# The causal triangle of the score maxima, added by TensorE in place of VectorE

**Profile.** How to read it: one execution, slowest core, us unless ns; L and a number is a source line. 1 busy time by engine, 2 the same in 40 slices (tenths; PEclk the granted TensorE clock), 3 DMA queues, 4 the chain that set the end, 5 groups by cost and what they waited for, 6 DMA issues and landing times. The chain is left out here.

```text
span 5889.0 us, 69174 instructions
## 1 busy us (share of the span) xinstructions
PE 5275.3 (90%) x27886; PEld 1716.5 (29%) x27886; DVE 2752.2 (47%) x3206; ACT 3176.3 (54%) x3203; POOL 2217.9 (38%) x1113
## 2 busy tenths in 40 slices
PE   6869999999999999988989689999886788888889
PEld 2213333333333333333244311111342111111123
DVE  6664455454545453014541410000246999988723
ACT  3355545555555555521022389999224677777861
POOL 1108898989898899924634000000000000000000
PEclk7859999999999999999999799999896799999999
DMA  1000000000000000000000120000203000000010
GB/s 50 15 0 1 1 1 1 1 1 1 1 1 1 1 1 1 1 20 22 2 0 4 39 96 10 20 11 2 77 27 118 18 11 11 11 11 11 7 45 31
DMA packets 64432, 100.75 MB, mean 17 GB/s; under 512 B 9846, under 2 KB 49880, under 8 KB 62000
## 3 DMA queue, kind: packets, MB, share of 16 engines
q1 hardware_dynamic: 63906, 95.50, 4.8%
q10 hardware_dynamic: 206, 0.83, 0.0%
HBM read 70.85 MB, written 25.31 MB: 16 GB/s over the span
## 5 line engine op out<-in xcount | busy, mean ns | idle before, releaser
L2434 ACT ACTIVATE Pr<-ps,key_bias 128x1024 f32<-128x1024 f32 x816 | 892.8, 1114 | 1015.4 <-PE ps L2326 1013.4
L2522 DVE TENSOR_REDUCE red<-ps 128x2 f32<-128x1024 f32 (+1 forms) x767 | 907.6, 1185 | 959.8 <-PE ps L2311 954.5
L2580 POOL TENSOR_TENSOR Ps<-Ps,Pr 128x1024 f32<-128x1024 f32 x400 | 946.0, 2365 | 215.9 <-ACT Pr L2434 215.9
L2589 POOL TENSOR_TENSOR Ps<-Ps,Pr 128x1024 f32<-128x1024 f32 x400 | 947.7, 2369 | 0.0
L3207 DVE TENSOR_REDUCE red<-ps 128x1 f32<-128x512 f32 (+3 forms) x1024 | 877.4, 907 | 95.7 <-PE ps L3080 76.0
L3163 ACT ACTIVATE Pr<-ps 128x1024 f32<-128x1024 f32 x816 | 786.2, 1021 | 228.2 <-PE ps L3090 227.3
L2324 PE MATMUL ps<-Q,Kr 64*128 64x512 f32 x3264 | 841.9, 594 | 0.5 <-DVE red L2522 0.2
L2343 PE MATMUL ps<-Pr,Vc 128*64 128x512 f32 x3264 | 790.0, 605 | 0.0
L3337 ACT ACTIVATE Pr<-ps 128x2048 f32<-128x2048 f32 x467 | 726.5, 2029 | 3.4 <-PE ps L3300 3.3
L3080 PE MATMUL ps<-Kp,Q 52*128 52x512 bf16 (+1 forms) x1664 | 442.6, 412 | 170.6 <-DVE red L3207 124.9
L3103 PE MATMUL ps<-Pr,V 128*9 128x512 f32 x3264 | 436.1, 606 | 0.0
(11 more groups left out here) (578 smaller groups left out, 5219.0 us busy)
## 6 DMA issues: line engine op xcount, KB each, us to landing
L_dram_K<-parts SPq DMA_DIRECT2D x26, 384.0 KB, 3.2
Kp<-L_dram_K SPq DMA_DIRECT2D x14, 624.0 KB
L_dram_K<-parts SPq DMA_DIRECT2D x26, 256.0 KB, 2.9
wB<-L_ffn_shares SPq DMA_DIRECT2D x1, 6144.0 KB
w<-L_ffn_experts_w_dram SPq DMA_DIRECT2D x24, 256.0 KB
Kp<-L_dram_K SPq DMA_DIRECT2D x14, 416.0 KB
wB<-L_ffn_shares SPq DMA_DIRECT2D x1, 3584.0 KB, 12.7
ctx<-ctx_dram SPq DMA_DIRECT2D x13, 256.0 KB, 7.5
```

Source lines behind the costliest of these rows:

```text
L2434: nc.scalar.activation(Pr[:, t % 4, half].rearrange("p a n -> p (a n)"), ps[:, 2 * half:2 * half + 2, :].rearrange("p a n -> p (a n)"), AC ...
L2522: nc.vector.tensor_reduce(red[:, g // C % 2, q, :, g % C], ps[:, maxima_bank(g, s, steps, q):maxima_bank(g, s, steps, q) + 2, 0:ctx.keys_i ...
L2580: nc.gpsimd.tensor_tensor(into, into, src, ALU.add).then_inc(*summed0.up())
L2589: nc.gpsimd.tensor_tensor(into, into, src, ALU.add).then_inc(*summed1.up())
```

**Starting point.**

| what | before |
|---|---|
| time, median of 3 (lowest to highest) | 5889.34 us (5887.56 to 5891.16) |
| the profiled execution: its time, its span | 5890.79 us, 5889.0 us |
| TensorE busy, share of the span | 5275.3 us, 90% |
| VectorE busy | 2752.2 us, 47% |
| ScalarE busy | 3176.3 us, 54% |
| GpSimd busy | 2217.9 us, 38% |
| granted TensorE clock, mean of the span | 0.937 |

**Task.**

```python
q = _rope(einsum('kd,bsd->bsk', W_Q, x).reshape(B, S, 16, 8))   # k likewise; v without rope
scores = einsum('bhqd,bhkd->bhqk', q, k) * scale
causal = tril(ones((S, S), dtype=bool))
scores = where(causal[None, None], scores, -inf)
attn = softmax(scores, axis=-1)
out = einsum('bhqk,bhkd->bhqd', attn, v)
return einsum('dv,bsv->bsd', W_O, out.reshape(B, S, D))
```

**Modification.** In a maxima unit that holds the diagonal, each head's product no longer ends its accumulation in the bank. Behind the two products come two more matmuls, one for each bank, that add identity times triangle, both bf16, onto the last 128 columns. VectorE's addition and its semaphore are gone; VectorE reduces at once. A bf16 copy of the triangle is made among the constants at the start, by VectorE.

```diff
         def maxima(n, slot):
-            b, i, lo, width, pair, _ = maxima_units[n]
+            b, i, lo, width, pair, diagonal = maxima_units[n]
...
             for x in range(2):
                 a = 2 * pair + x
-                mm = nc.tensor.matmul(ps[:, 2 * slot + x, 0:width], lhsT=Q16[row_tile(a), g, i * 128:(i + 1) * 128], rhs=K16[row_tile(a), lo:lo + width], start=True, stop=True)
+                mm = nc.tensor.matmul(ps[:, 2 * slot + x, 0:width], lhsT=Q16[row_tile(a), g, i * 128:(i + 1) * 128], rhs=K16[row_tile(a), lo:lo + width], start=True, stop=not diagonal, skip_group_check=True)
+            if diagonal:
+                for x in range(2):
+                    mm = nc.tensor.matmul(ps[:, 2 * slot + x, width - 128:width], lhsT=k.consts.ident16[:], rhs=k.consts.below16[:], start=False, stop=True,
+                                          skip_group_check=True)
             mm.then_inc(*maxima_mm.up())
...
     def dve():
-        below = k.consts.below[:].unsqueeze(1).to_broadcast([128, 2, 128])
...
                 nc.vector.wait_ge(*maxima_mm.at(n + 1))
-                if diagonal:
-                    nc.vector.tensor_tensor(ps[:, banks, width - 128:width], ps[:, banks, width - 128:width], below, ALU.add).then_inc(*shaded.up())
-                    nc.vector.wait_ge(*shaded.at(diagonals_m.index(n) + 1))
...
         nc.vector.wait_ge(*made.at(2))
         nc.vector.tensor_copy(self.ident16[:], self.ident[:]).then_inc(*copied.up())
+        nc.vector.wait_ge(*made.at(3))
+        nc.vector.tensor_copy(self.below16[:], self.below[:]).then_inc(*copied.up())
```

More of the change, by code:

```diff
@@ L1373, in causal_attention @@
         "weights", "ones_set", "qk_mm", "rotating", "q_set", "q16_set", "k_set", "k16_set")
-    maxima_mm, shaded, reduced, negated, turned, rows_set, scored, exp_done, selected, weighed, out_copied, zeroed = k(
-        "maxima_mm", "shaded", "reduced", "negated", "turned", "rows_set", "scored", "exp_done", "selected", "weighed", "out_copied", "zeroed")
+    maxima_mm, reduced, negated, turned, rows_set, scored, exp_done, selected, weighed, out_copied, zeroed = k(
+        "maxima_mm", "reduced", "negated", "turned", "rows_set", "scored", "exp_done", "selected", "weighed", "out_copied", "zeroed")
     sums_mm, inverted, heads_mm, scaled, out_mm, x_added = k("sums_mm", "sums_inverted", "heads_mm", "scaled", "out_mm", "x_added")
@@ L1424, in causal_attention @@
             plan += [("scores", s_of[b][x]), ("scores", s_of[b][x + 1])]
-    diagonals_m = [n for n, u in enumerate(maxima_units) if u[5]]
     diagonals_s = [n for n, u in enumerate(score_units) if u[5]]
@@ L1596, in dve @@
             if kind == "maxima":
-                b, i, lo, width, pair, diagonal = maxima_units[n]
+                b, i, lo, width, pair, _ = maxima_units[n]
                 c, g = blocks[b]
                 nc.vector.wait_ge(*maxima_mm.at(n + 1))
-                if diagonal:
-                    nc.vector.tensor_tensor(ps[:, banks, width - 128:width], ps[:, banks, width - 128:width], below, ALU.add).then_inc(*shaded.up())
-                    nc.vector.wait_ge(*shaded.at(diagonals_m.index(n) + 1))
                 if c == 0:
@@ L3385, in __init__ @@
         self.ones, self.ones_col, self.ones16 = k.tile(stack, "ones", [1, 128]), k.tile(stack, "ones_col", [128, 1]), k.tile(stack, "ones16", [128, 16])
-        self.ident16 = k.tile(stack, "ident16", [128, 128], BF16)
+        self.ident16, self.below16 = k.tile(stack, "ident16", [128, 128], BF16), k.tile(stack, "below16", [128, 128], BF16)
         self.causal, self.below = k.tile(stack, "causal", [128, 128]), k.tile(stack, "below", [128, 128])
@@ L3399, in __init__ @@
         nc.gpsimd.affine_select(out=self.below[:], in_=self.below[:], compare_op=ALU.is_ge, fill=MASKED, base=0,
-                                pattern=[[-1, 128]], channel_multiplier=1)
+                                pattern=[[-1, 128]], channel_multiplier=1).then_inc(*made.up())
         nc.vector.wait_ge(*made.at(2))
         nc.vector.tensor_copy(self.ident16[:], self.ident[:]).then_inc(*copied.up())
+        nc.vector.wait_ge(*made.at(3))
+        nc.vector.tensor_copy(self.below16[:], self.below[:]).then_inc(*copied.up())
 def build(nc, io, counts, layers):
```

**Predicted.** No engine is saturated in the attention loop; TensorE and VectorE take turns, meeting at the slots. About 18 us of waiting gone less 6.5 us of matmuls gives 11.5 us, plus 1 us of clock: 5877 us, range 5862 to 5891 us.

**After the run.** Run time stayed within half a per cent, down by 0.46%.

| | before | after |
|---|---|---|
| time, median (lowest to highest, runs) | 5889.34 us (5883.63 to 5893.73, 5) | 5864.15 us (5860.79 to 5865.49, 5) |
| ratio of after to before, 95% interval | | 0.9954 (0.9942 to 0.9966) |
| the profiled execution: time, span | 5890.79, 5889.0 us | 5865.31, 5863.6 us |

What follows compares the result with a forecast made beforehand.

Steps and rivals of the forecast that it cites:

- TensorE's 27.5 us of waiting for VectorE's maxima: First layer's attention loop, three slots of scores: TensorE waits 27.5 us behind VectorE's maxima; about 18 us expected to go.
- the three rows that made the 27.5 us: Profile waits of TensorE for VectorE's maxima at the three slots of scores: 15.5, 6.7 and 5.3 us.
- The loop is at 56 to 250 us: The change acts only in the first layer's attention loop, about 56 to 250 us; the rest is untouched.
- The added matmuls cost 0.2 us a unit: Maxima units: 128 added bf16 matmuls at 0.1 us each, 13 us in all; about half falls into waits, 6.5 us counts.
- the two rows behind the 13 us: Nearest profiled matmuls: 32 bf16 of 32 rows, 2.2 us, 0.07 each; 64 full fp32, 16.1 us, 0.25 each.
- For all but the clock the sum is 11.5 us: Attention loop: about 18 us of waiting gone, less 6.5 us of added matmuls that counts, gains 11.5 us.
- Denser work may raise the clock a little, 1 us: Attention loop: TensorE's granted clock, 0.59 in 100-120 us and 0.91 in 200-220 us, may rise a little, 1 us.
- the range: Whole kernel time forecast at 5877 us, between 5862 and 5891 us.
- The bf16 copy of the triangle costs nothing: At the start: one small operation under the initial loads, expected to cost nothing.
- The rival: TensorE's order paces the loop; little of 27.5 us returns, products cost 19 us, near 5903 us; slower by over 0.2%: 0.1.

**Why the prediction was right in direction and half in size.**

The main cause of the 25 us is that VectorE's addition, 0.43 us in each of 64 maxima units, no longer lies between a product of TensorE and the release of its slot, the pair of PSUM banks that TensorE needs again three units later. With the addition taken away and no matmul put in its place the kernel took 5861.45 us against 5888.67 us, 27.2 us less; with the matmuls put in and the addition kept it took 5896.18 us, 7.5 us more. With the matmuls in and VectorE given the same work back behind the release it took 5870.06 us, so 18.6 us of the gain need only the shorter delay. The gain came on two ways of about equal size: TensorE stood still less, and TensorE's clock was higher.

"The loop" is here the stretch from the first maxima product to the last addition into X, 234.1 us before and 207.9 us after. Point by point:

- *No engine is saturated; TensorE and VectorE meet at the slots, and about 18 us of TensorE's 27.5 us of waiting for VectorE's maxima go.* It held, with a reservation. In the three rows that made the 27.5 us the waits fell to 8.6 us, 18.9 us less. But with the addition taken away and no matmul put in they fell by 10.1 us only, to 17.4 us, though that kernel was no slower; the rest of the 18.9 us is waiting that the added matmuls fill.
- *The loop is at 56 to 250 us.* It runs from 34 to 268 us. Left out were the first maxima, which have no scores beside them: with 8 of the 64 additions they took 17.5 us before and 13.9 us after, so 3.6 us of the gain.
- *The added matmuls cost 0.2 us a unit, 13 us, of which half counts, 6.5 us.* Removing them saved 2.5 us by the medians and 5.2 us by the loops; adding them beside VectorE's addition cost 7.5 us. The size was about right. One of the two rows behind the 13 us was no price, though: its 32 products counted 2.2 us before and 3.8 us after, as products that lie side by side share their busy time. A pair of the added matmuls shows 0.28 to 0.29 us in the timeline at full clock and 0.39 us at half. The Trainium skill, page "TensorE: Matmul & The Clock Gate", section "Wait — 56ns, not 53.3ns?", gives 55.6 ns from start to start of 128 columns at full clock and 106.7 ns at half. The 0.10 to 0.11 us between the pairs lie close to twice the difference of these, 0.10 us.
- *For all but the clock the sum is 11.5 us.* At an equal mean clock of 0.80 the loop took 234.1 us before and 220.9 us after, 13.2 us less: TensorE stood still 27.0 us less and was busy 13.8 us more, where the forecast has 24.5 us (18 that go and 6.5 that are filled) and 13 us. This part of the sum was right in mechanism and nearly in size, as far as the one execution at that clock tells.
- *Denser work may raise the clock a little, 1 us.* This is the term that was mis-sized. TensorE's granted clock in the loop was 0.80 before and 0.87 in two of three profiled executions of the changed kernel, whose loops took 207.9 and 207.2 us; in the third it stayed at 0.80, and then the loop took 220.9 us. So about 13 us came through the clock, all of it in TensorE's busy time. Forecast were 12.5 us in all; measured, 25.2. The time fell into the range, near its fast end.
- *The bf16 copy of the triangle costs nothing.* The loop began 2.1 us later after the change. Of these, 1.9 us came from products ahead of the loop, whose first pair took 2.05 us instead of 1.10; of the three other kernels with the copy two took 1.10 us and one 2.05 us, so the copy alone does not make it. Why TensorE was slow there stays open.
- *The rival, a loop paced by TensorE's own order and a time near 5903 us.* It held only where TensorE ran at half clock and nearly without a wait: the stretch of the loop behind the first maxima, at a clock of 0.50, became only 0.3 us shorter of 17.7.

The clock did not rise because of the new matmuls: without them it was 0.88, and with them beside VectorE's addition 0.78. It went with the delay on TensorE's way: 0.78 to 0.80 in three profiles with VectorE's addition ahead of the release, 0.87 or 0.88 in four of five without it, among them 0.87 with VectorE's work given back behind the release. That a shorter delay raises the clock is thereby likely and not shown, as the fifth stayed at 0.80. The same page, section "What's actually happening", says that the throttled clock is the default and activity releases it. The runs agree so far as fewer waits went with a higher clock, and they set a limit on it: in two kernels with the same VectorE additions, 128 more matmuls did not raise it. What made the clock fall in one execution of the same instructions and not in another stays open; it wasn't tried.

**What to carry to other kernels.**

Where two engines take turns on a small ring of buffers, look for short operations between the producer and the release of its buffer: moving one off that path can pay even if the producer takes over the work. Do not take the fall of a wait in the profile for the gain, as added work of the waiting engine fills waits too; compare its busy and its standing time in the stretch. Price the clock as a term of its own: read the granted clock of the stretch, and where it lies between its two levels, count what the waits you remove may give back beside their own length. Compare more than one profile before a difference in a stretch is put down to the code, as one kernel's loop of 208 us took 221 us in another execution.

**What the runs showed of the hardware that was not expected.**

- The granted clock repeats with a kernel and yet is not fixed by it. Two executions of the kernel before had the same loop within 0.1 us (234.08 and 234.18 us, clock 0.80 and 0.79), while the kernel after took two courses, 207.9 and 207.2 us at 0.87 and 220.9 us at 0.80.
- The same group at the same place of the same program ran at very different speed: eight fp32 products against the identity took 1.16 or 2.08 us, eight products with V 1.05 or 1.90 us.
- The clock already differed ahead of the loop, where the instructions are the same: the first pair of products with W_Q took 1.10 us in both profiles of the kernel before, 2.05 us in all three of the kernel after, and either in the kernels of the experiments. In one of the three profiles of the kernel after the granted clock reads 1.00 there and in two 0.50, so a duration is the safer sign.
- The kernel whose TensorE had more to do while VectorE still added the triangle (both engines adding it) spread most: 5884.20 to 5912.86 us over ten runs, against 5885.39 to 5894.08 us over fourteen of the kernel before.
